# Blending the convolution kernels: TensorE products with a gate matrix in place of elementwise blends and row-block copies

**Trace summary.** The page is one execution under the profiler, slowest core; times in us unless marked ns, Lnnn a source line. Parts: engine busy times, 40 slices in busy tenths (PEclk is TensorE's granted clock), DMA queues, the critical chain, the costliest instruction groups (busy, mean ns, idle before and its releaser), DMA issues.

```text
span 145.3 us, 3883 instructions; the slowest of 8 cores (141.9 to 145.3 us)
## 1 busy us (share of the span) xinstructions
PE 98.6 (68%) x1590; PEld 66.8 (46%) x1590; DVE 116.1 (80%) x297; ACT 78.7 (54%) x129; POOL 48.2 (33%) x59
## 2 busy tenths in 40 slices
PE   0002826799449980199476999999788898299920
PEld 0002111355224640056243546799788794298810
DVE  3357999999996799999999978999637759839770
ACT  4002994076803797009950959999857094243620
POOL 4000697009330399603723836055000000000550
PEclk9999999999965999569997799999959999869997
DMA  4999999999992000000078000489304700000696
GB/s 102 223 309 292 349 323 340 338 345 325 327 348 93 0 0 0 0 0 5 5 148 178 6 0 0 103 207 273 76 5 118 209 7 5 0 5 7 183 264 207
DMA packets 13217, 20.78 MB, mean 143 GB/s; under 512 B 7056, under 2 KB 11024, under 8 KB 12176
## 3 DMA queue, kind: packets, MB, share of 16 engines
q1 hardware_dynamic: 13200, 20.54, 47.9%
HBM read 15.82 MB, written 4.72 MB: 141 GB/s over the span
## 4 chain that ended last, share of the span: by engine, by line
DVE 54%; PE 25%; issue 8%; DMA 5%; ACT 3%; SPq 1%; POOL 1%; DVEq 0%
PE bank L1254 5%; DMA sml<-in_small 5%; PE bank L1075 5%; DVE w2n L770 4%; DVE g_a L705 4%; DVE o_room L795 4%; DVE kwacc L763 4%; PE bank L1135 3%; DVE bst L811 3%; DVE o_room L794 3%; PE bank L1119 3%; PE bank L1276 3%; DVE w1n L770 3%; DVE xin L802 2%; DVE u L859 2%
## 5 line engine op out<-in xcount | busy, mean ns | idle before, releaser
L1075 PE MATMUL bank<-g_a,w1s 128*64 128x480 f16 x90 | 22.8, 417 | 11.2 <-DVE xin L802 9.3
L1075 PE MATMUL bank<-o_room,w2n 128*64 128x480 f16 (+1 forms) x90 | 23.1, 417 | 4.6 <-DVE o_room L795 4.6
L1076 PE MATMUL bank<-o_room,w2s 128*64 128x480 f16 (+1 forms) x90 | 23.2, 417 | 0.0
L1076 PE MATMUL bank<-g_b,w1n 128*64 128x480 f16 (+1 forms) x90 | 22.1, 410 | 0.0
L1075 PEld LDWEIGHTS bank<-g_a,w1s 128*64 128x64 f16 x90 | 10.8, 124 | 20.7 <-DVE w1s L773 10.4
L367 POOL TENSOR_TENSOR o_room<-o_room 128x480 f16<-128x480 f32 (+3 forms) x16 | 12.4, 776 | 21.8 <-ACT o_room L466 21.0
L464 ACT ACTIVATE o_room<-bank,kb,wsc 128x480 f32<-128x480 f32 (+2 forms) x12 | 8.0, 680 | 17.8 <-PE bank L1076 17.8
L1075 PEld LDWEIGHTS bank<-o_room,w2n 128*64 128x64 f16 x90 | 10.6, 124 | 14.5 <-issue 9.9
L421 POOL TENSOR_TENSOR o_room<-t_hl,o_room 96x384 f32<-96x384 f32 x4 | 3.9, 996 | 34.6 <-ACT t_hl L565 34.6
L431 ACT ACTIVATE norm<-xin,nrm 128x576 f32<-128x576 f32 (+1 forms) x6 | 6.1, 1020 | 15.6 <-DVE nrm L687 15.6
L346 POOL TENSOR_TENSOR g_b<-norm,g_b 128x576 f16<-128x576 f32 (+1 forms) x5 | 7.4, 1479 | 13.9 <-ACT g_b L438 13.6
(11 more groups left out here) (156 smaller groups left out, 270.9 us busy)
## 6 DMA issues: line engine op xcount, KB each, us to landing
corn<-in_corners SPq DMA_DIRECT2D x6, 1088.0 KB, 20.9
corn<-in_corners SPq DMA_DIRECT2D x2, 1360.0 KB, 33.2
xin<-in_x SPq DMA_DIRECT2D x6, 384.0 KB, 8.4
x_scratch<-xin SPq DMA_DIRECT2D x8, 288.0 KB, 5.6
o_room<-x_scratch SPq DMA_DIRECT2D x16, 144.0 KB, 3.1
out<-o_room SPq DMA_DIRECT2D x2, 576.0 KB, 4.3
out<-o_room SPq DMA_DIRECT2D x4, 288.0 KB, 3.6
wx<-in_weights SPq DMA_DIRECT2D x2, 384.0 KB, 8.5
```

The lines of the kernel that those rows point to most:

```text
L1075: nc.tensor.matmul(ps[0:64, 0:ng[0] * W], left[:, wp, d, :], lo[:, gp, a:a + ng[0], d:d + W], **edge)
L1076: ins = nc.tensor.matmul(ps[64:128, 0:ng[1] * W], right[:, wp, d, :], hi[:, gp, a:a + ng[1], d:d + W], **edge)
```

**Old kernel.**

| what | value |
|---|---|
| time, median of 3 runs | 148.0 us (147.72 to 148.05) |
| the profiled execution: span of the slowest core | 145.3 us (cores: 141.9 to 145.3 us) |
| busy: TensorE, VectorE | 98.6 us (68%), 116.1 us (80%) |
| busy: ScalarE, GpSimd | 78.7 us (54%), 48.2 us (33%) |
| chain that ended last, by engine | VectorE 54%, TensorE 25%, issue 8%, DMA 5%, ScalarE 3% |
| mean granted TensorE clock | 0.910 of full speed |

**Reference program.**

```python
def _L0_conv_ref(x, ...):            # on the group-normalised x
    gate = softmax(x.mean(axis=(-2, -1)) @ gate_w.T + gate_b)          # 7 experts
    kw1 = einsum('be,eoihw->boihw', gate, experts_w1) + conv1_w        # one 3x3 kernel an image, 32x32 channels
    kw2 = einsum('be,eoihw->boihw', gate, experts_w2) + conv2_w
    kb1, kb2 = gate @ experts_b1 + conv1_b, gate @ experts_b2 + conv2_b
    return x + conv(relu(conv(x, kw1) + kb1), kw2) + kb2
x = x + _L0_conv_ref(_gn(x))         # x: 16 x 32 x 96 x 96, fp32
x = x + _L1_conv_ref(_gn(x))         # Fourier layer with 33 x 33 modes kept
```

**Modification.** The weights are laid out anew: 7 x 16 partitions hold the experts by half of the input channels, 16 more the plain kernel, with a zero row of the kernel on either side. VectorE spreads the gate into a matrix (gate_mat), and for each kernel TensorE forms 16 fp32 products of 128x32 with 128x192, whose outputs lie in PSUM already summed and in both orders of row blocks. VectorE reads PSUM twice, for the high and the low part. The blends on GpSimd and VectorE and the copies between partitions fall away. The scale is taken from sums of squares, which ScalarE forms and TensorE adds up, by an inverse root in place of the largest values. The constants are loaded in two parts, the first kernel's weights between them. Three copies of image 0 into g_a go from ScalarE to VectorE. The products for image 1 stand in the middle of conv 2, part 3, of image 0.

```diff
-WS = 2.0 ** 8
-BS = 2.0 ** 13
+WS = 2.0 ** 14
+OS = 2.0 ** 4
+BS = 2.0 ** -8
+CB = C // 2
+NB = C // CB
+NG = E * CB
+KH = 3
...
+        wx = sb("wx", [P, 2, NB, KH + 2, DX * C])
...
+        gate_mat = sb("gate_mat", [P, NB, C])
+        kern = [sb(f"kern{v}", [P, 2, 2, DX, M], F16) for v in range(2)]
+        (w1n, w1s), (w2n, w2s) = ([k[:, :, n] for n in range(2)] for k in kern)
+        wsq = sb("wsq", [P, 3])
+        wsc = sb("wsc", [P, 14])
+        w_pow, w_rt, w_inv, w_sc, ps_sc = wsc[:, 0:3], wsc[:, 3:6], wsc[:, 6:9], wsc[:, 9:11], wsc[:, 11:13]
...
-            sp.dma_start(cst[:], consts).then_inc(const_ld, 16)
-            sp.dma_start(sml[:], small).then_inc(const_ld, 16)
-            for v in range(2):
-                sp.dma_start(wx[:, v], weights[:, v]).then_inc(weights_ld[v], 16)
+            sp.dma_start(cst[:, 0:N_EARLY], consts[:, 0:N_EARLY]).then_inc(const_ld[0], 16)
+            sp.dma_start(wx[:, 0, :, 1:1 + KH], weights[:, 0]).then_inc(weights_ld[0], 16)
+            sp.dma_start(cst[:, N_EARLY:], consts[:, N_EARLY:]).then_inc(const_ld[1], 16)
+            sp.dma_start(sml[:], small).then_inc(small_ld, 16)
+            sp.dma_start(wx[:, 1, :, 1:1 + KH], weights[:, 1]).then_inc(weights_ld[1], 16)
...
-            def gated_kernels(v, s):
-                pool.wait_ge(gate_done, s + 1)
-                pool.wait_ge(weights_ld[v], 16)
-                step(nc.gpsimd.tensor_tensor(gated, wx[:, v], gate[:, s].unsqueeze(2).to_broadcast([P, EB, DX * C]), ALU.mult))
-            def blend(v, s):
-                if s > 0:
-                    pool.wait_ge((kw1_done, kw2_done)[v], 2 * s)
-                step(nc.gpsimd.tensor_tensor(gated[:, 0:4], gated[:, 0:4], gated[:, 4:8], ALU.add))
-                step(nc.gpsimd.tensor_tensor(gated[:, 0:2], gated[:, 0:2], gated[:, 2:4], ALU.add))
-                nc.gpsimd.tensor_tensor(kwacc[:, v], gated[:, 0], gated[:, 1], ALU.add).then_inc(blended, 1)
...
+            def weight_squares():
+                n_wk = KH * DX * C
+                for v in range(2):
+                    act.wait_ge(weights_ld[v], 16)
+                    unread_sq = u_room[:, NB * n_wk * v:NB * n_wk * (v + 1)].rearrange("p (b n) -> p b n", b=NB)
+                    nc.scalar.activation(unread_sq, wx[:, v, :, 1:1 + KH].rearrange("p b k n -> p b (k n)"),
+                                         ACT.Square, accum_out=wsq[:, v:v + 1]).then_inc(wsq_rows, 1)
+                act.wait_ge(small_ld, 16)
+                nc.scalar.activation(u_room[:, 4 * n_wk:4 * n_wk + EB], eb[:, 0], ACT.Square, scale=BS, accum_out=wsq[:, 2:3]).then_inc(wsq_rows, 1)
...
+            weight_squares()
             normalise(0, 0)
             g_high(0, 0)
             normalise(0, 1)
             gate_exps(0)
             g_high(0, 1)
-            copy_ga(0)
             normalise(0, 2)
             g_high(0, 2)
             normalise(0, 3)
             g_high(0, 3)
-            copy_ga(2)
-            copy_ga(3)
...
-            def gate_logits(s):
+            def gate_most(s):
                 dve.wait_ge(gate_sum, s + 1)
-                step(nc.vector.tensor_tensor(lg[:], lg_ps, gateb, ALU.add))
-                nc.vector.tensor_reduce(nmx[:], lg[:], AX_X, ALU.max, negate=True).then_inc(gate_max, 1)
+                nc.vector.tensor_reduce(nmx[:], lg_ps[s], AX_X, ALU.max, negate=True).then_inc(gate_max, 1)
+            def gate_spread(s):
+                dve.wait_ge(gate_exp, s + 1)
+                if s > 0:
+                    dve.wait_ge(kern_done[1], s)
+                nc.vector.scalar_tensor_tensor(out=gcol_junk[:], in0=ge[:], scalar=1.0, in1=const("sel"), op0=ALU.mult, op1=ALU.mult,
+                                               accum_out=gcol[:]).then_inc(gcol_done, 1)
+                step(nc.vector.reciprocal(gden[:, 1:2], gden[:, 0:1]))
+                dve.wait_ge(gcol_done, s + 1)
+                nc.vector.tensor_scalar(gate_mat[0:NG].rearrange("p b c -> p (b c)"), const("place", NG), gcol[0:NG], gden[0:NG, 1:2],
+                                        ALU.mult, ALU.mult).then_inc(spread_done, 1)
 
             def gates(s):
...
-            def blend_first(e):
-                if e > 0:
-                    dve.wait_ge(blend_step, e)
-                nc.vector.scalar_tensor_tensor(out=kwacc[:, 0], in0=wx[:, 0, e], scalar=gate[:, 0, e:e + 1],
-                                               in1=wx[:, 0, E] if e == 0 else kwacc[:, 0], op0=ALU.mult, op1=ALU.add).then_inc(blend_step, 1)
-            def spread_rows(v, t, done):
-                wn, ws = ((w1n, w1s), (w2n, w2s))[v]
-                for q in range(DX):
-                    ins = nc.vector.tensor_copy(wn[C * q + C:C * q + 2 * C, t, :, C:M], wn[C * q:C * q + C, t, :, 0:C])
-                step(ins)
-                nc.vector.tensor_copy(ws[0:64, t], wn[64:128, t])
-                nc.vector.tensor_copy(ws[64:128, t], wn[0:64, t]).then_inc(done, 1)
...
+            def scales():
+                dve.wait_ge(wsq_all, 1)
+                step(nc.vector.tensor_scalar(w_pow, wsq_ps, 1e-30, None, ALU.add))
+                step(nc.vector.tensor_scalar(w_rt.bitcast(I32), w_pow.bitcast(I32), -0.5, float(0x5F3759DF), ALU.mult, ALU.add))
+                nc.vector.tensor_scalar(w_sc, w_rt[:, 0:2], WS, None, ALU.mult)
+                step(nc.vector.reciprocal(w_inv, w_rt))
+                nc.vector.tensor_scalar(ps_sc[:, 0:1], w_inv[:, 0:1], w_rt[:, 2:3], OS / WS / GS, ALU.mult, ALU.mult)
+                nc.vector.tensor_scalar(ps_sc[:, 1:2], w_inv[:, 1:2], w_inv[:, 2:3], 1 / OS / WS, ALU.mult, ALU.mult)
+                step(nc.vector.tensor_scalar(eb[:, 0], eb[:, 0], w_rt[:, 2:3], OS, ALU.mult, ALU.mult))
 
             def weights_high(v, s):
-                wn, done = ((w1n, kw1_done), (w2n, kw2_done))[v]
-                if (v, s) != (0, 0):
-                    dve.wait_ge(blended, 2 * s + v)
                 if s > 0:
                     dve.wait_ge((c1_ps, c2_ps)[v], NCH * s)
-                step(nc.vector.tensor_scalar(wn[:, 0, :, 0:C], kwacc[:, v].rearrange("p (d c) -> p d c", d=DX), w_sc[:, v:v + 1], None, ALU.mult))
-                spread_rows(v, 0, done)
+                dve.wait_ge(kern_done[v], s + 1)
+                nc.vector.tensor_scalar(kern[v][:, 0].rearrange("p n d m -> p (n d m)"), kern_ps[v][:, 0:2 * DX * M], w_sc[:, v:v + 1], None,
+                                        ALU.mult).then_inc((kw1_done, kw2_done)[v], 1)
 
             def weights_low(v, s):
-                wn, done = ((w1n, kw1_done), (w2n, kw2_done))[v]
-                step(nc.vector.scalar_tensor_tensor(out=wn[:, 1, :, 0:C], in0=kwacc[:, v].rearrange("p (d c) -> p d c", d=DX), scalar=w_sc[:, v:v + 1],
-                                                    in1=wn[:, 0, :, 0:C], op0=ALU.mult, op1=ALU.subtract))
-                spread_rows(v, 1, done)
+                done = (kw1_done, kw2_done)[v]
+                dve.wait_ge(done, 2 * s + 1)
+                nc.vector.scalar_tensor_tensor(out=kern[v][:, 1].rearrange("p n d m -> p (n d m)"), in0=kern_ps[v][:, 0:2 * DX * M],
+                                               scalar=w_sc[:, v:v + 1], in1=kern[v][:, 0].rearrange("p n d m -> p (n d m)"),
+                                               op0=ALU.mult, op1=ALU.subtract).then_inc(done, 1)
...
-            largest_weights(0)
-            gate_logits(0)
-            largest_weights(1)
-            largest_bias()
+            dve.wait_ge(const_ld[1], 16)
+            nc.vector.tensor_copy(gate_mat[96:P].rearrange("p b c -> p (b c)"), const("place")[96:P])
+            gate_most(0)
+            scales()
+            gate_spread(0)
             gates(0)
-            blend_first(0)
-            blend_first(1)
-            scales(0)
-            blend_first(2)
-            scales(1)
-            blend_first(3)
-            blend_first(4)
+            biases(0)
             copy_ga(0, 0)
-            blend_first(5)
-            scales(2)
-            scales(3)
-            blend_first(6)
-            dve.wait_ge(blend_step, E)
             weights_high(0, 0)
-            scales(4)
             weights_low(0, 0)
             copy_ga(0, 1)
-            scales(5)
-            scales(6)
-            dve.wait_ge(scale_step, 6)
-            biases(0)
+            weights_high(1, 0)
             copy_ga(0, 2)
+            weights_low(1, 0)
             copy_ga(0, 3)
             prep_stats(1)
-            weights_high(1, 0)
-            weights_low(1, 0)
             copy_ob(0, 0)
             copy_ob(1, 0)
             copy_ob(2, 0)
             prep_norm(1)
             copy_ob(3, 0)
-            gate_logits(1)
+            gate_most(1)
             copy_ob(4, 0)
+            gate_spread(1)
...
+            def weight_sums():
+                pe.wait_ge(wsq_rows, 3)
+                nc.tensor.matmul(wsq_ps, const("ones"), wsq[:], start=True, stop=False)
```

(113 more changed lines are left out.)

56 lines of the change are left out of this document (3 added, 53 removed).

**Predicted.** VectorE was taken to bound the kernel up to about 72 us, TensorE more and more after that. The sum was 148.0 - 13 (conv 1 of image 1 earlier) - 2.5 = 132.5 us, between 128 and 140.

**Effect.** Faster: a run takes 11.0% less time than it did.

The changed kernel took 131.17 us (median of 4 runs, 130.31 to 132.01) beside 147.86 us before, 16.7 us less. The ratio is 0.8904, with a 95% interval of 0.8823 to 0.8986, and by it the change is worth 16.2 us.

A forecast was written before the change was run, and what follows sets the result against it.

The forecast's parts named there:

- VectorE bounds the first half: Up to about 72 us VectorE sets the end with blends, shifted kernel copies, image copies and statistics, while TensorE waits.
- its relief is nearly all on the path: About 21 us off VectorE, less what is added, nets about 17 us, nearly all on the path.
- The eight evictions from PSUM: Work added to VectorE: eight 128x384 reads of PSUM at about 0.55 us each, 4.4 us in all.
- the old evictions: The kernel before's evictions from PSUM, put at 2.6 us where the new ones take 4.4 us.
- the second pair of kernels: Gives up to 4 us more, of which TensorE's own work leaves perhaps 2; the sum took 2.5 us.
- GpSimd's relief makes shared copies faster: GpSimd loses its blends, so copies it shares get faster; no size given.
- Conv 2 of image 0 should begin some 11 us earlier: Start of the second convolution of image 0, claimed some 11 us earlier.
- The products, 1 to 2 us a kernel: Short TensorE products, four column blocks side by side, 1 to 2 us a kernel, partly in its idle time.
- the scale ahead of the gate: Scale waits for weights, biases and squares before the gate column is spread; later start put at 6 us in the slower case.
- Conv 1 of image 1 some 13 us earlier: Start of the first convolution of image 1, claimed some 13 us earlier; the 13 us in the sum.
- The 2.5 us for the rest: The sum's second term, 2.5 us beyond the 13; the second pair of kernels was to leave perhaps 2.
- The strongest way to the other side: Half clock in denser convolutions, 10 us, and later start, 6 us, leave no gain: 149 us; slower given 0.04.

**Why the prediction was right, and which of its steps missed.**

The main cause. VectorE's own list set the time up to about 72 us, and 40 small copies between partitions, which built the row blocks of the convolution kernels, were the largest part of it. With these copies alone left out the kernel before fell from 146.9 to 135.2 us; put back into the changed kernel they raised it from 131.2 to 141.9 us. GpSimd's gated sums are the second part: with them alone left out the kernel before took 140.3 us, 6.6 us less (8.0 by the ratio). With both and six of VectorE's seven blend steps left out it took 128.4 us, so what the change removes is enough for all of the 16.7 us, without the new loads or the new scale.

That VectorE bounds the first half and that its relief is nearly all on the path: right. The prediction put VectorE's net relief at 17 us and the time at 132.5 us; VectorE's busy time fell by 14.9 us (116.1 to 101.2) and the time by 16.7, to 131.2 us. The eight evictions from PSUM were put at 0.55 us each and took 0.61 us, 4.9 us in all. The 2.6 us given to the old evictions are in the trace of the kernel before (0.8, 0.6, 0.6 and 0.6 us), though not in the rows cited for them. The sum took 2.5 us for the second pair of kernels where the text ahead of it left perhaps 2.

That GpSimd's relief makes shared copies faster: right, but carried no figure. It is worth 6.6 us taken alone (8.0 by the ratio). VectorE did not wait for the sums themselves, its steps ran longer beside them: three small copies took 2.07 us beside the sums and 0.57 us without them, a copy of the image 1.15 and 0.47 us. The longest such copy, 2.47 us, stood beside GpSimd's split of the image and took 2.48 us with the sums gone.

The step that missed: "Conv 2 of image 0 should begin some 11 us earlier". It began 6.8 us earlier (41.6 to 34.8 us, medians of the cores). With the sums, the copies and six blend steps left out of the kernel before, and nothing put in their place, it began 9.7 us earlier (at 31.9 us). That kernel keeps one blend and the largest-value reductions, so the split is rough: some 1.3 of the missing 4.2 us were relief put too high, and some 2.9 us are the price of what the change adds ahead of conv 2. Of that work the prediction had counted the evictions and the image copies. The products, 1 to 2 us a kernel, and the scale ahead of the gate it named and gave no place in the sum. Conv 1 began only 1.2 us earlier than before, and 3.7 us later than with the work merely left out (24.8 against 21.1 us), because the gate matrix now stands behind 3 us of scale steps and TensorE then forms both kernels' products before the first convolution. The timeline of the changed kernel (start us, length us) shows what stands ahead of conv 1:

```profile
15.44 1.05 DVE L710 TENSOR_SCALAR wsc<-wsc 128x3 int32<-128x3 int32 x1
...
17.06 1.12 DVE L715 TENSOR_SCALAR sml<-sml,wsc 128x8 f32<-128x8 f32 x1
...
18.50 1.23 DVE L693 TENSOR_SCALAR gate_mat<-cst,gcol,gden 112x64 f32<-112x64 f32 x1
19.78 2.79 PE L1053 MATMUL bank<-wx,gate_mat 128*32 128x192 f32 x32 [2.42 <-DVE gate_mat L693]
22.50 1.46 PE L989 MATMUL bank<-cst 128*128 128x512 f16 x3
23.89 2.07 PE L1053 MATMUL bank<-wx,gate_mat 128*32 128x192 f32 x32
25.89 0.39 PE L1000 MATMUL bank<-g_a,kern 128*64 128x480 f16 x1
...
26.11 0.37 PE L1000 MATMUL bank<-g_a,kern 128*64 128x480 f16 x1
```

Products and fillers hold TensorE for 6.1 us, the products alone for 2.8 and 2.1 us. The three VectorE steps shown, of 3, 8 and 64 elements a partition, take 1.05 to 1.23 us and are of the stretched kind: GpSimd splits the image from 15.22 to 16.47, 16.91 to 18.15 and 18.43 to 19.68 us, and each of them ends just behind one of these. But an earlier conv 1 alone does not bring conv 2 forward: with the gate spread first conv 1 began 1.9 us earlier, and with the second kernel's products moved back 1.6 us earlier, and in both conv 2 began 0.6 to 1.2 us later than in the changed kernel. In the first case TensorE stopped for 2.2 us in the middle of conv 1, on every core, for VectorE's statistics of image 1. It summed them at 31.6 us, against 31.5 us in the changed kernel, where 2 of the 8 cores had that wait. Behind it the granted clock was 0.50 for a time on 4 of the 8 cores. In the second case conv 1 began at half the pace and had the products inside it. So two things come due at nearly the same time ahead of conv 2 in the changed kernel, TensorE's added work and VectorE's list up to these statistics, and both would have to shrink. How the 2.9 us divide between the scale steps, the products and the evictions no run took apart.

"Conv 1 of image 1 some 13 us earlier": its first product came 10.3 us earlier (60.3 to 50.0 us) and its first relu 11.9 us earlier, so much of what was short at conv 2 came back, in the stage where GpSimd's sums for both kernels had stood. The 2.5 us for the rest: 4.8 us behind that relu, of which 2.5 us up to the second normalisation of image 0. The remaining 2.3 us lie in the Fourier stage, which the change does not touch; no run took the clock apart there.

The strongest way to the other side, a denser convolution at half the granted clock, did not come about. On the slowest core of each the clock was at 0.50 from 42 to 47 us before, and at 0.52 from 42 to 45.5 us after (columns as in the stretch from 63 to 76 us above; the first row is the kernel before):

```profile
42.00:47.00 5.00, 5.00 (x26) 2.42 (x26) 3.67 (x19) 1.35 (x1) 0.00 (x0) 0.50 0.44 178
...
42.00:45.50 3.50, 3.50 (x22) 1.63 (x20) 3.28 (x12) 3.50 (x3) 0.00 (x0) 0.52 0.73 269
```

Over the whole span the mean clock rose from about 0.91 to 0.965. Conv 1 of image 0 also ran faster from its start: before, its pairs of products followed each other every 0.40 us until about 30 us, at the 1.2 GHz level, on 6 of the 8 cores, having begun after 1.9 us of waiting (the granted clock reads 1.00 there all the same); in the changed kernel every 0.205 us from the first on all 8, at 2.4 GHz, right behind the fp32 products. That is 1.7 us of the gain (1.2 us at the first product, 2.9 us at the first relu). The two first pairs in the kernel before:

```profile
26.16 0.61 PE L1075 MATMUL bank<-g_a,w1s 128*64 128x480 f16 x1 [1.89 <-DVE w1s L773]
...
26.56 0.61 PE L1075 MATMUL bank<-g_a,w1s 128*64 128x480 f16 x1
```

**What to carry to other kernels.**

Count the instructions of the engine that bounds a stage, not their data: 40 copies of 96 elements a partition cost 10.8 us here, and TensorE made their result, in the wanted layout and already summed, in 1.4 to 2.8 us a kernel. Load GpSimd with work beside VectorE's copies only where their stretching is off the path. And when a chain is shortened, look at what comes due next: bringing the first convolution forward by 1.6 to 1.9 us did not bring the second one forward, in one case because TensorE then stopped for 2.2 us in the middle of it, for statistics that came no earlier.

**What the runs showed of the hardware.**

The fp32 products of 128x32 with 128x192, 16 to a kernel in four column blocks, have no single price. In the changed kernel's timeline:

```profile
46.62 2.81 PE L1053 MATMUL bank<-wx,gate_mat 128*32 128x192 f32 x64
```

Two kernels' products took 2.81 us here, 1.4 us a kernel, in the midst of conv 2; for image 0 one kernel's took 2.79 us after a wait of 2.4 us and the next 2.07 us. With the gate spread first, where TensorE had waited only 0.2 us, they took 1.95 and 1.51 us. So the same work doubles in length behind an idle stretch, although the granted clock reads 1.00 from 19.8 to 22.5 us: the record of the clock does not show this loss, and the spacing of the products does. The Trainium skill, TensorE: Matmul & The Clock Gate, section What's actually happening, has an idle TensorE at 1.2 GHz and a busy one at 2.4 GHz; the spacings of 0.40 and 0.205 us agree.

A VectorE step on 8 elements a partition takes up to 1.12 us beside a GpSimd instruction, and 0.22 us in the kernel before, where it stood clear of one. Small steps on a chain are stretched just as large ones are.
